# First layer's rounds of a transformer block: seven products whose shared partial sums VectorE copies between PSUM banks

### Which function is being tuned?

```python
def reference(X, Wq, bq, Wk, bk, Wv, bv, W1, b1, W2, b2):      # X: 16 x 4096 x 1024
    xn = layernorm(X)
    Q, K, V = xn @ Wq + bq, xn @ Wk + bk, xn @ Wv + bv
    A = softmax(tril(Q @ K.T) / sqrt(1024), axis=2)
    attn = A @ V
    h = gelu(xn @ ternary(W1).T + b1)        # W1: 4096 x 1024, entries -1, 0, 1 after rounding
    ffn = h @ ternary(W2).T + b2
    return X + attn + ffn
```

### What was edited?

The seven products are arranged anew, so that partial sums are shared: A (product 1) is copied by VectorE from its PSUM bank to bank B, TensorE adds product 3 onto B and product 4 onto A, VectorE copies B to bank C, TensorE adds product 5 onto B and product 6 onto C, VectorE copies B to bank D, and TensorE adds product 7 onto D. Product 2 (E) is copied to SBUF by ScalarE, and VectorE adds it onto B and C in place. GELU then reads PSUM, not SBUF. Two parities of banks serve neighbouring rounds; D uses E's bank again. The sums and differences of xn and W1 quarters change with this (four of xn instead of five, one in-place difference of W1 instead of two); some are now made from the one before.

```diff
--- before.py
+++ after.py
@@ -125,8 +125,7 @@
     w1x = w2s[:, 0:24576]
     xnt16 = xnt[:].bitcast(F16)
 
-    scp = xnt[:, 26624:32768].bitcast(F32)
-    ctm = r2[:, 0:4096]
+    esb = r2[:, 0:1024]
 
     r1h = r1[:].bitcast(F16)
 
@@ -166,6 +165,8 @@
 
     def bank(b, w=512):
         return ps[:, b * 512:b * 512 + w]
+
+    ps8 = ps[:].rearrange("p (b c) -> p b c", b=8)
 
     def bank16(b):
         return ps[:, b * 512:(b + 1) * 512].bitcast(BF16)
...
@@ -376,8 +376,12 @@
 
     def xn_sums(i):
         b11, b12, b21, b22 = (bq(i, k, h, xnt) for k in range(2) for h in range(2))
-        return ((bsum(i, 0), b11, b22, ALU.add), (bsum(i, 1), b11, b12, ALU.add), (bsum(i, 2), b21, b22, ALU.add),
-                (bq(i, 0, 1, xnt16), b12, b22, ALU.subtract), (bq(i, 1, 0, xnt16), b21, b11, ALU.subtract))
+        return ((bsum(i, 0), b12, b11), (bsum(i, 1), b22, bsum(i, 0)),
+                (bq(i, 0, 1, xnt16), b22, b12), (bsum(i, 2), b21, bsum(i, 1)))
+
+
+    def fbank(R, which):
+        return {"A": 0, "C": 1, "D": 4, "E": 4, "B": 5}[which] + R % 2 * 2
 
 
     def w1q(i, k):
@@ -416,7 +420,7 @@
         return 12 * (m // 7) + (2, 4, 5, 6, 8, 10, 12)[m % 7]
 
 
-    OBANK = (6, 0, 1, 2, 3, 7)
+    OBANK = (0, 1, 6, 2, 3, 7)
 
 
     def sync_prog(sp):
...
@@ -586,7 +590,7 @@
         gp.wait_ge(pe_t, NT)
         gp.wait_ge(v_dot, NT)
 
-        gp.wait_ge(v_df, 16)
+        gp.wait_ge(v_df, 8)
         gp.wait_ge(v_fin, 2)
 
         def load_wv(j):
@@ -601,8 +605,10 @@
                    (w2q(0, 1), w2q(0, 1), w2q(1, 1), ALU.subtract))
         for i in range(2, NG):
             gp.wait_ge(d_xr[i % 2], 16 * (i // 2))
-            for out, a, b, op in xn_sums(i):
-                gp.tensor_tensor(out, a, b, op).then_inc(p_xs, 1)
+            for n, (out, a, b) in enumerate(xn_sums(i)):
+                if i > 2 or n > 0:
+                    gp.wait_ge(p_xs, 4 * (i - 2) + n)
+                gp.tensor_tensor(out, a, b, ALU.subtract).then_inc(p_xs, 1)
             if i - 2 < 5:
                 gp.wait_ge(d_w2q, 16 * 4)
                 out, a, b, op = w2_sums[i - 2]
...
@@ -784,42 +790,41 @@
         for u in range(8):
             us = slice(u * 256, (u + 1) * 256)
             a11, a12, a21, a22 = (w1q(i, k)[:, :, us] for i in range(2) for k in range(2))
-            for s, x, y in ((2, a11, a12), (1, a21, a22), (0, a11, a22)):
-                v.tensor_tensor(w1sum(s)[:, :, us], x, y, ALU.add, saturate=False).then_inc(v_w1, 1)
+            s1, s2, s4 = (w1sum(n)[:, :, us] for n in range(3))
+            for n, (out, x, y, op) in enumerate(((s1, a21, a22, ALU.add), (s2, s1, a11, ALU.subtract), (s4, a12, s2, ALU.subtract))):
+                if n > 0:
+                    v.wait_ge(v_w1, 3 * u + n)
+                v.tensor_tensor(out, x, y, op, saturate=False).then_inc(v_w1, 1)
         v.wait_ge(pe_s, tb(NG))
         v.wait_ge(d_xs, 16 * NG)
-        for out, x, y, op in xn_sums(1):
-            v.tensor_tensor(out, x, y, op).then_inc(v_xs, 1)
+        for n, (out, x, y) in enumerate(xn_sums(1)):
+            if n > 0:
+                v.wait_ge(v_xs, n)
+            v.tensor_tensor(out, x, y, ALU.subtract).then_inc(v_xs, 1)
         for u in range(8):
             us = slice(u * 256, (u + 1) * 256)
             a11, a12, a21, a22 = (w1q(i, k)[:, :, us] for i in range(2) for k in range(2))
             v.wait_ge(pe_h, 4 * (u + 1))
-            for x, y in ((a12, a22), (a21, a11)):
-                v.tensor_tensor(x, x, y, ALU.subtract, saturate=False).then_inc(v_df, 1)
-
-        def four(t):
-            return t.rearrange("p (q s c) -> p q s c", q=2, c=256)
+            v.tensor_tensor(a21, a11, a21, ALU.subtract, saturate=False).then_inc(v_df, 1)
 
         for R in range(NR):
-
-            c = four(ctm[:, R % 2 * 2048:(R % 2 + 1) * 2048])
-            s = four(scp[:, R % 2 * 1536:(R % 2 + 1) * 1536])
-            x = four(ps[:, 2 * 512:4 * 512])
-            y = four(ps[:, 4 * 512:6 * 512])
-            m1 = ps[:, (6 + R % 2) * 512:(7 + R % 2) * 512].rearrange("p (q c) -> p q c", q=2).unsqueeze(2).to_broadcast([128, 2, 2, 256])
+            bA, bB, bC, bD = (bank(fbank(R, x)) for x in "ABCD")
+            e = esb[:, R % 2 * 512:(R % 2 + 1) * 512]
+            v.wait_ge(pe_f, 7 * R + 1)
             if R >= 2:
                 v.wait_ge(a_g, 4 * (R - 1))
-            v.wait_ge(pe_x, R + 1)
-            v.wait_ge(a_s, 2 * R + 1)
-            v.tensor_tensor(c[:, :, 0:4:3, :], x, s[:, :, 0:2, :], ALU.subtract).then_inc(v_c, 1)
-            v.wait_ge(a_s, 2 * R + 2)
-            v.tensor_tensor(c[:, :, 1:3, :], x, s[:, :, 1:3, :], ALU.add).then_inc(v_c, 1)
-            v.wait_ge(pe_m, R + 1)
-            v.wait_ge(v_c, 4 * R + 1)
-            v.tensor_tensor(c[:, :, 0:4:3, :], c[:, :, 0:4:3, :], m1, ALU.add).then_inc(v_c, 1)
-            v.wait_ge(pe_y, R + 1)
-            v.wait_ge(v_c, 4 * R + 3)
-            v.tensor_tensor(c[:, :, 0:4:3, :], c[:, :, 0:4:3, :], y, ALU.add).then_inc(v_c, 1)
+            else:
+                v.wait_ge(pe_p1, 1)
+                v.wait_ge(a_h, NFT)
+            v.tensor_copy(bB, bA).then_inc(v_k, 1)
+            v.wait_ge(pe_f, 7 * R + 3)
+            v.tensor_copy(bC, bB).then_inc(v_k, 1)
+            v.wait_ge(pe_f, 7 * R + 5)
+            v.wait_ge(a_s, R + 1)
+            v.tensor_copy(bD, bB).then_inc(v_k, 1)
+            v.tensor_tensor(bB, bB, e, ALU.add).then_inc(v_c, 1)
+            v.wait_ge(pe_f, 7 * R + 6)
+            v.tensor_tensor(bC, bC, e, ALU.add).then_inc(v_c, 1)
 
 
         def rcol(k):
...
@@ -1082,33 +1087,33 @@
 
                     a.wait_ge(d_hs[c % 3], 16 * (c // 3))
                 else:
-                    a.wait_ge(pe_y, 8 * (NG - 2))
-            a.wait_ge(v_c, 4 * R + 4)
-            ct = ctm[:, R % 2 * 2048:(R % 2 + 1) * 2048].rearrange("p (q i g a c) -> p q g a i c", q=2, i=2, g=2, a=2)
-            for q in range(2):
-                for g in range(2):
+                    a.wait_ge(pe_f, 7 * 8 * (NG - 2))
+            for g in (1, 0):
+                first = fbank(R, "AD"[g])
+                if g == 1:
+                    a.wait_ge(pe_f, 7 * R + 7)
+                a.wait_ge(v_c, 2 * R + 2 - g)
+                for q in range(2):
                     t = 2 * u + q
-                    a.activation(h6(hc(i, u // 2))[:, :, g, t % 4], ct[:, q, g], AF.Gelu,
+                    w = ps8[:, first:first + 2, q * 256:(q + 1) * 256].rearrange("p i (a c) -> p a i c", a=2)
+                    a.activation(h6(hc(i, u // 2))[:, :, g, t % 4], w, AF.Gelu,
                                  bias=b1l[:, t + 16 * g:t + 16 * g + 1]).then_inc(a_g, 1)
 
         a.wait_ge(d_xs, 16 * NG)
         for R in range(NR):
-            sc = scp[:, R % 2 * 1536:(R % 2 + 1) * 1536].rearrange("p (q s) -> p q s", q=2)
-            w = ps[:, 0:1024].rearrange("p (q s) -> p q s", q=2)
-            a.wait_ge(pe_w, R + 1)
-            if R >= 2:
-                a.wait_ge(v_c, 4 * (R - 2) + 2)
-            a.activation(sc[:, :, 0:512], w, AF.Copy).then_inc(a_s, 1)
-            a.activation(sc[:, :, 512:768], w[:, :, 0:256], AF.Copy).then_inc(a_s, 1)
             if R >= 1:
                 gelus(R - 1)
+            a.wait_ge(pe_f, 7 * R + 2)
+            if R >= 2:
+                a.wait_ge(v_c, 2 * (R - 1))
+            a.activation(esb[:, R % 2 * 512:(R % 2 + 1) * 512], bank(fbank(R, "E")), AF.Copy).then_inc(a_s, 1)
         gelus(NR - 1)
 
         for s in range(3):
             a.wait_ge(d_hs[s], 16 * (4 * (NG - 1) // 3))
         for P in range(2, 2 * NG):
             if P == 2:
-                a.wait_ge(pe_y, NR)
+                a.wait_ge(pe_f, 7 * NR)
             else:
 
                 a.wait_ge(pe_o, 7 * (P - 2) + 4)
@@ -1261,58 +1266,53 @@
                              xnt[:, j * 512:(j + 1) * 512], start=j == 0, stop=j == NJ - 1)
             k.then_inc(pe_h, 1)
 
-        def half(b, h, w, f, x):
-
-            for j in range(4):
-                k = t.matmul(bank(b)[:, h * 256:(h + 1) * 256], w[:, j, f * 128:(f + 1) * 128], x[:, j, :],
-                             start=j == 0, stop=j == 3)
-            return k
+        def pair(R, which, w, x, fresh=False):
+
+            u = R % 8
+            for q in range(2):
+                f = 2 * u + q
+                for j in range(4):
+                    k = t.matmul(bank(fbank(R, which))[:, q * 256:(q + 1) * 256], w[:, j, f * 128:(f + 1) * 128], x[:, j, :],
+                                 start=fresh and q == 0 and j == 0, stop=j == 3, skip_group_check=True)
+            k.then_inc(pe_f, 1)
 
 
         for R in range(NR):
             i, u = R // 8 + 1, R % 8
-            b11, b22 = bq(i, 0, 0, xnt), bq(i, 1, 1, xnt)
             if R == 0:
 
                 t.wait_ge(a_e, tb(NG))
+                for b in (1, 3, 7):
+                    k = t.matmul(bank(b), ident[:], w1s[:, 0:512], start=True, stop=True)
+                k.then_inc(pe_p1, 1)
                 t.wait_ge(v_w1, 24)
```

(65 more changed lines are left out.)

### Where does the old version spend its time?

The page is one execution under the profiler, slowest core; times in us unless marked ns, Lnnn a source line. Parts: engine busy times, 40 slices in busy tenths (PEclk is TensorE's granted clock), DMA queues, the critical chain, the costliest instruction groups (busy, mean ns, idle before and its releaser), DMA issues.

```text
span 2541.0 us, 42930 instructions; the slowest of 8 cores (2532.3 to 2541.0 us)
## 1 busy us (share of the span) xinstructions
PE 2503.7 (99%) x15506; PEld 1490.9 (59%) x15588; DVE 1854.7 (73%) x2700; ACT 941.1 (37%) x1717; POOL 468.7 (18%) x349
## 2 busy tenths in 40 slices
PE   7999999999999999999999999999999999999999
PEld 3545445544444888888888886444444444444444
DVE  4755776678678777777777777877777777777774
ACT  3676666554444666666666663000000000000000
POOL 0011120001220664421131110111111111111110
PEclk9999999999999999999999999999999999999999
DMA  9666874343333422322222233455454555455441
GB/s 265 199 197 199 240 202 151 127 133 123 114 119 119 142 101 113 121 101 100 117 111 107 100 109 104 148 151 157 157 169 159 161 162 162 159 163 173 154 160 63
DMA packets 104368, 369.27 MB, mean 145 GB/s; under 512 B 11440, under 2 KB 27840, under 8 KB 90592
## 3 DMA queue, kind: packets, MB, share of 16 engines
q1 hardware_dynamic: 64448, 227.99, 26.8%
q0 software_dynamic: 21280, 73.50, 10.3%
q10 hardware_dynamic: 18432, 65.02, 8.2%
HBM read 251.09 MB, written 117.47 MB: 145 GB/s over the span
## 4 chain that ended last, share of the span: by engine, by line
PE 95%; DMA 3%; DVE 1%; issue 1%; ACTq 0%; ACT 0%; SPq 0%; POOL 0%; DVEq 0%; POOLq 0%
PE ps L1267 29%; PE ps L1340 28%; PE ps L1161 18%; PE ps L1148 9%; PE ps L1348 7%; PE ps L1260 2%; DMA out<-w2s 1%; PE ps L1128 1%; PE ps L1170 1%; DMA w2s<-wkt 1%; PE ps L1321 1%; DMA w1s<-rrd 0%; ACTq L1013 0%; DVE w1s L900 0%; DVE w2s L853 0%
## 5 line engine op out<-in xcount | busy, mean ns | idle before, releaser
L1161 PE MATMUL ps<-xnt,r 128*128 128x512 bf16 (+3 forms) x2252 | 466.0, 361 | 2.3
L1267 PE MATMUL ps<-xnt,w1s 128*128 128x256 f16 x3840 | 458.4, 273 | 0.0
L1267 PEld LDWEIGHTS ps<-xnt,w1s 128*128 128x128 fp8e4 x3840 | 375.7, 98 | 43.5
L1267 PE MATMUL ps<-xnt,w2s 128*128 128x256 bf16 (+1 forms) x2880 | 353.6, 273 | 0.0
L1161 PEld LDWEIGHTS ps<-xnt,r 128*128 128x128 bf16 x2304 | 216.8, 98 | 222.0
L663 DVE TENSOR_REDUCE r<-ps 128x1 f32<-128x512 f32 (+3 forms) x288 | 183.5, 643 | 167.7 <-PE ps L1161 164.1
L1091 ACT ACTIVATE r<-r,b1l 128x512 f16<-128x512 f32 x472 | 301.1, 718 | 0.0
L1267 PEld LDWEIGHTS ps<-xnt,w2s 128*128 128x128 fp8e4 x2880 | 281.8, 98 | 32.8
L814 DVE TENSOR_TENSOR r<-ps,xnt 128x1024 f32<-128x1024 f32 x120 | 146.9, 1224 | 156.6 <-PE ps L1267 156.6
L985 ACT ACTIVATE ps<-ps,r 128x512 f32<-128x512 f32 (+3 forms) x288 | 179.9, 625 | 156.0 <-DVE r L663 155.3
L1148 PE MATMUL ps<-xnt,r 128*128 128x512 bf16 x1002 | 222.4, 379 | 2.7 <-ACT xnt L1008 1.5
(11 more groups left out here) (136 smaller groups left out, 3133.2 us busy)
## 6 DMA issues: line engine op xcount, KB each, us to landing
hs<-r SPq DMA_DIRECT2D x60, 1024.0 KB, 3.8
r<-x SPq DMA_DIRECT2D x93, 512.0 KB, 6.3
xnt<-xs SPq DMA_DIRECT2D x30, 1024.0 KB, 5.9
w1s<-hs ACTq DMA_DIRECT2D x60, 512.0 KB, 6.6
r<-hs ACTq DMA_DIRECT2D x60, 512.0 KB, 6.6
w2s<-x SPq DMA_DIRECT2D x35, 512.0 KB, 4.8
w2s<-w1t POOLq DMA_DIRECT2D x32, 512.0 KB, 8.3
xs<-xnt SPq DMA_DIRECT2D x16, 1024.0 KB, 4.9
```

Source lines behind the costliest of these rows:

```text
L1161: m = t.matmul(b, qt[:, o:o + 128], xnt[:, c * 4096 + j * 512:c * 4096 + j * 512 + w], start=j == 0, stop=j == NJ - 1)
L1267: k = t.matmul(bank(b)[:, h * 256:(h + 1) * 256], w[:, j, f * 128:(f + 1) * 128], x[:, j, :], start=j == 0, stop=j == 3)
```

### What were the times without the change?

| | |
|---|---|
| time, median of 3 runs | 2544.1 us (2541.3 to 2544.9) |
| span of the profiled execution | 2541.0 us (cores 2532.3 to 2541.0) |
| TensorE busy, whole span | 2503.7 us, 99% |
| VectorE, ScalarE, GpSimd busy, whole span | 1854.7, 941.1, 468.7 us |
| rounds (826 to 1562 us): TensorE busy | 736.00 of 736.00 us |
| rounds: VectorE, ScalarE, GpSimd busy | 566.85, 473.04, 229.67 us |
| granted TensorE clock, mean of the core | 0.998 |
| chain of waits: share of the rounds' matmuls (L1267) | 29% |

### What was predicted before the run?

TensorE was taken to bound the kernel in the first layer's rounds; 2544 us before, plus 112 us of stalls for copies, less 2 us behind the last round, gave 2654 us, range 2608 to 2692.

### Did it help?

Change in run time: +4.0%.

The changed kernel takes 2643.6 to 2646.3 us against 2541.0 to 2544.9 us: 1.040 times the time before, 95% interval 1.0385 to 1.0414, about 101 us slower. (Some executions of either kernel ran with one die at a lower granted clock; they are left out here as in the ratio.) The forecast was 2654 us with a range of 2608 to 2692.

The account below looks back on a forecast made before the run.

Parts of the forecast that it names:

- the change takes nothing off TensorE: First-layer rounds: 56 matmuls of 256 columns a round in both kernels, so TensorE saves nothing; the removed work lies on idle engines.
- The price of a copy: Three times a round: 0.34 + 0.65 to 0.69 + 0.14 to 0.24 us against 0.88 us, stall 0.25 to 0.39, likeliest 0.31.
- the forecast of 112 us: Total TensorE stall for three copies in each of 120 rounds: 360 x 0.31 = 112 us, bounds 90 and 140 us.
- VectorE itself would not be short of time: In the rounds: three copies and two additions, about 3.4 us of a 6.1 us round, so VectorE does not queue.
- The saving behind the last round: Behind the last round, GELUs start without the last addition, which may save some 2 us.
- The way to the other side: Rounds: double-speed copy, 0.34 + 0.40 + 0.14 = 0.88 us, no stall, 2541 us; chances 0.02 faster, 0.04 within 0.2%.

### Why was the prediction right?

**The main cause.** The kernel is 101 us slower because TensorE, which had no gap in the 120 rounds of the first layer, now stands still three times a round until VectorE has copied a partial sum from one PSUM bank to another. The product beside a copy takes 0.87 us; from its start to TensorE's restart pass 1.12 to 1.18 us. The three stalls of 0.31, 0.25 and 0.31 us make 0.87 us a round and 104 us in 120 rounds. With the copies and their waits left out, the rounds' matmuls took 733.5 us, as in the kernel before, instead of 837.8 us.

**That the change takes nothing off TensorE** held: 6720 matmuls of 256 columns in the rounds before and after. ScalarE's busy time fell from 941 to 816 us and VectorE's from 1855 to 1696 us, and the kernel became slower, for neither set the pace there. (Of ScalarE's copying, put at half, two thirds went, 1536 columns to 512 a round; nothing hung on it.)

**The price of a copy** was forecast as a sum of three terms: VectorE's start 0.34 us after the start of the next, independent product, 0.65 to 0.69 us for the copy, and 0.14 to 0.24 us from its end to TensorE's restart. Less the product, this gave a stall of 0.31 us; the profile shows 0.31, 0.25 and 0.31 us. The copy took 0.70 us, just above its bounds, and the restart 0.14 us, the lower end of its own. That the two errors cancel is luck. For one of the three copies the start was mis-sized: 0.27 us, not 0.34. The 0.34 had been read from an instruction that has, behind its wait for TensorE, one more wait, for work of ScalarE that was done by then. The first and the third copy have such a second wait, the middle one has not. So the forecast of 112 us was 8 us above the 104 us in the rounds. With the second wait, which is met early, put first, the two other copies began at 0.27 us as well and the rounds fell by 17.3 us.

**That VectorE itself would not be short of time** held: it is busy 141 of 300 us in the rounds, and idle for TensorE before each copy.

**The saving behind the last round** was put at 2 us, because GELU need not wait for the last addition, and is 3.4 us in the median of the cores. The size is near, but the reason given is not what the trace shows TensorE waiting for. In the kernel before, it waits once in the second layer for VectorE's first sums of h (engine and line, what it waited for: us in total, times, longest):

```profile
PE ps L1340 <- DVE xnt L867: 2.3, 1, 2.3
```

VectorE begins these sums 2.3 us after the last product's end before, since its passes for the last round still run, and right at its end after. In the kernel after, this wait is gone on all eight cores; an idle time of 0.5 us before a weight load is left. How much of the 3.4 us the earlier GELUs have a part in is not shown.

**The way to the other side**, copies at twice the speed that just fit beside a product, did not come about: 512 f32 columns took 0.70 us and 256 took 0.43 us, 1.05 ns for each further column. The Trainium skill, VectorE: DVE Perf Modes, section "Why PSUM operands drop a tier", says that an operand in PSUM holds fp32 work at the single rate. The trace agrees: the copy of 512 columns took 0.70 us and not the 0.40 us that twice the speed would give. But the threshold was near where that rival had it, at the length of the product: with copies of 256 columns, 0.34 + 0.43 + 0.14 = 0.91 us stood against 0.87 us, and the kernel took 2554.6 us.

**Not a cost of the hand-over as such.** With all 360 hand-overs kept, the kernel lost 12.4 us in the rounds when the copies were half as long, and 29.7 us when two products instead of one stood beside two of the three full copies. Both are close to what the sum of the three terms gives (10 and 30 us). With two products beside two of its copies the same scheme took 2573 us against 2644 us. That is still 30 us more than the kernel before.

What stays open: behind the rounds a core or two take some 10 us more than the others, which also made the run without copies 2547.5 us when 2537 to 2543 us were expected. In that run VectorE waited 6.7 and 9.1 us on these two cores for a transfer from memory, and TensorE for VectorE; why the transfer came late there, and how much of the 10 us it accounts for, is not shown.

### What carries over to other kernels?

When a saturated engine is made to wait for another in the middle of its stream, write down the round trip: the end of the producing work, the waits in the other engine's queue, its pass, the restart; then count the independent work that stands beside it. Here 1.18 us met 0.87 us, and one more product beside the copy made the stall vanish, while relief for idle engines was worth nothing. And where an instruction has two waits, the one that is met early belongs ahead of the one that is met late: that was worth 0.072 us each time.

### What did the runs show of the hardware?

A wait that has long been met, but stands in VectorE's queue behind the wait that is met last, costs 0.07 us on the path: 17.3 us in 240 of them.

A stall of TensorE below some 0.3 us is hardly seen in its own idle column, where overlapping matmuls of 273 ns cover it: 46.7 us of idle time are shown before the rounds' matmuls, for 104 us lost. The idle time of the weight loads with releaser "issue" showed all 360.

A stream of matmuls of 256 columns, each with a weight load of its own, takes 733.5 us / 6720 = 0.109 us each at a granted clock of 1.00. The Trainium skill, TensorE: Matmul & The Clock Gate, section "Back-to-back issue gap", gives N/2.4 + 2.5 ns for the gap of matmuls taken by themselves, an estimate of 109 ns at 256 columns, and says that this formula misses where each matmul has a weight load of its own. The trace has such loads, 6720 of them, and still comes to the 109 ns of the formula; here the measurement decides.
